# First pair prepared tile by tile, its gate bias product behind its first key product, and expert weights in two buffers behind the third pair's tokens

### What does this kernel compute?

```python
def reference(x, h0, qkv_weight, proj_weight, proj_bias, gate_w, expert_w):
    h = swap(x)                               # two levels, stride 2, 8 taps: 750 -> 192 tokens
    for _ in range(2):
        h = afb1d_low(h, h0)
    h = swap(h)
    z = layernorm(h)
    q, k, v = split(relu(z @ qkv_weight.T))   # 32 heads of 8 channels
    vk = einsum('bnhe,bnhd->bhed', append_ones(v), k)
    o = einsum('bhed,bnhd->bnhe', vk, q)
    h = h + (o[..., :8] / (o[..., 8:] + 1e-15)) @ proj_weight.T + proj_bias
    z = layernorm(h)
    e = argmax(z @ gate_w.T)                  # one of 8 experts for each token
    return h + z + z @ expert_w[e].T
```

### Which lines change?

The first pair's filter is ordered by tiles, and each tile has its own signal, its own copy out of PSUM, flip, and split. The attention weights are split ahead of the first pair's tokens on VectorE, and the first pair's statistics come behind its splits. The gate's weight products run in bank `b0` between the flips of the second and third tile, and the gate's bias product behind the first tile's keys and values; seven of the ten warm-up matmuls around the first pair are left out and three remain. The expert weights get two buffers, both loaded behind the third pair's tokens; the zero rows are stored later. The split of the second half moves from step 2 to step 1 on ScalarE, and each half's split on VectorE becomes two pieces at other places of steps 1 and 2. The identity matrix is loaded ahead of the other constants. The core of the diff:

```diff
...
@@ -176,6 +176,7 @@
         kv_banks = ((b3, b4), (b5, b2), (b6, b7))
+        first_conv, first_flips = (b0, b1, b2), (b5, b6, b7)
         turned, product = (b3, b4), (b5[:, 0:C], b6[:, 0:C])
...
@@ -255,37 +257,37 @@
             sp.dma_start(second[:, :, :], windows(taps[1, :], 2 * GRP, 1).rearrange("m (o k) -> m o k", k=2)).then_inc(S["taps_loaded"], 16)
-            def load(s, a):
+            def load(s, a, between=None):
                 xs = xp[s]
...
                 for b in range(2):
+                    if b and between:
+                        between()
                     sp.dma_start(xb[a][:, NJ * b + 1:NJ * (b + 1), :],
...
                 sp.dma_start(wqkg[k][:, :], wqkgT[k * P:(k + 1) * P, :]).then_inc(S["wqkg_loaded"], 16)
-            load(0, 0)
-            sp.dma_start(consts[:, :], const_c).then_inc(S["const_loaded"], 16)
+            load(0, 0, lambda: sp.dma_start(ident, const_c[:, 0:P]).then_inc(S["ident_loaded"], 16))
+            sp.dma_start(consts[:, P:], const_c[:, P:]).then_inc(S["const_loaded"], 16)
             sp.dma_start(wprojb_sb[:, :, :], wprojb.rearrange("(k p) o -> p k o", p=P)).then_inc(S["wprojb_loaded"], 16)
...
             sp.dma_start(wproj, wprojT.rearrange("(k p) o -> p k o", p=P)).then_inc(S["wproj_loaded"], 16)
-            sp.dma_start(wexp, wexpT[0:P, :]).then_inc(S["wexp_loaded"], 16)
+            def step(s, a):
+                sp.wait_ge(S["conv_done"], s + 2)
+                load(s + 3, 1 - a)
+            step(-1, 1)
+            sp.dma_start(wexp[0], wexpT[0:P, :]).then_inc(wexp_loaded[0], 16)
+            sp.dma_start(wexp[1], wexpT[P:, :]).then_inc(wexp_loaded[1], 16)
+            step(0, 0)
             sp.wait_ge(S["zero_ready"], 1)
...
             sp.dma_start(margins, zero_row[:, :].rearrange("p (a c) -> p a c", a=1).to_broadcast([P, E, ROW])).then_inc(S["margin_stored"], 16)
-            def step(s, a):
-                sp.wait_ge(S["conv_done"], s + 2)
-                load(s + 3, 1 - a)
-            step(-1, 1)
-            step(0, 0)
-            sp.wait_ge(S["wexp_split"], 1)
-            sp.dma_start(wexp, wexpT[P:, :]).then_inc(S["wexp_loaded"], 16)
             with sp.Fori(0, NP // 2 - 2) as i:
...
@@ -386,11 +388,13 @@
                     ins.then_inc(S["hb_ready"], 1)
-                if isinstance(s, int) and s in (0, 1):
-                    pool.wait_ge(S["wexp_loaded"], 16 * (s + 1))
-                    own_channel = wexp.rearrange("p (e c) -> p e c", c=C)[:, :, s * P:(s + 1) * P]
-                    nc.gpsimd.tensor_tensor(own_channel, own_channel, ident.rearrange("p (a c) -> p a c", a=1).to_broadcast([P, E, P]), ALU.add).then_inc(S["wexp_plus"], 1)
+                if isinstance(s, int) and s == 0:
+                    pool.wait_ge(S["ident_loaded"], 16)
+                    for k in range(KC):
+                        pool.wait_ge(wexp_loaded[k], 16)
+                        own_channel = wexp[k].rearrange("p (e c) -> p e c", c=C)[:, :, k * P:(k + 1) * P]
+                        nc.gpsimd.tensor_tensor(own_channel, own_channel, ident.rearrange("p (a c) -> p a c", a=1).to_broadcast([P, E, P]), ALU.add).then_inc(S["wexp_plus"], 1)
             def tile(j, u, turn):
...
@@ -454,13 +458,36 @@
                 if isinstance(s, int) and s == -1:
-                    act.wait_ge(S["centred"], KC)
+                    def first_h(t):
+                        if t < TT - 1:
+                            act.wait_ge(S["conv_part"], t + 1)
+                        else:
+                            act.wait_ge(S["conv_done"], 1)
+                        nc.scalar.activation(h[0][:, t * C:(t + 1) * C], first_conv[t][:, 0:C], ACT.Copy).then_inc(S["h_part" if t < TT - 1 else "h_ready"], 1)
+                    def first_hi(t):
+                        if t < TT - 1:
+                            act.wait_ge(S["t1_part"], t + 1)
+                        else:
+                            act.wait_ge(S["t1_done"], 1)
+                        nc.scalar.activation(xT_hi[0][:, :, t * P:(t + 1) * P], first_flips[t][:, 0:C].rearrange("p (k t) -> p k t", k=KC),
+                                             ACT.Copy).then_inc(S["xT_hi_part" if t < TT - 1 else "xT_hi_ready"], 1)
                     for k in range(KC):
+                        act.wait_ge(S["centred"], k + 1)
                         nc.scalar.activation(wqkg_hi[:, k, :], wqkg[k][:, :], ACT.Copy).then_inc(S["wqkg_hi_ready"], 1)
+                        if k == 0:
+                            first_h(0)
+                    first_hi(0)
+                    first_h(1)
+                    first_h(2)
+                    first_hi(1)
+                    first_hi(2)
                 if isinstance(s, int) and s == 0:
...
                     keys_values_all(s, a)
-                if nxt:
+                if nxt and not (isinstance(s, int) and s == -1):
                     act.wait_ge(S["conv_done"], s + 2)
...
@@ -486,10 +513,10 @@
                     nc.scalar.activation(qT[a][:, 1, :], b3[:, 0:TT * P], ACT.Relu).then_inc(S["q1_ready"], 1)
-                if isinstance(s, int) and s == 2:
+                if isinstance(s, int) and s == 1:
                     experts_hi(1, 0)
                     experts_hi(1, 1)
-                if nxt:
+                if nxt and not (isinstance(s, int) and s == -1):
                     act.wait_ge(S["t1_done"], s + 2)
...
@@ -697,6 +724,12 @@
                 link(nc.vector.tensor_scalar(skip[:, EARLY:TILES], twice[:, :], const("lane"), float(BIG), ALU.is_gt, ALU.mult))
+            def experts_lo(k, part):
+                cols = slice(part * E * C // 2, (part + 1) * E * C // 2)
+                dve.wait_ge(S["wexp_hi_ready"], 2 * k + part + 1)
+                nc.vector.tensor_tensor(wexp_lo[:, k, cols], wexp[k][:, cols], wexp_hi[:, k, cols].bitcast(F32), ALU.subtract)
             def attention_lo(p, b):
...
@@ -710,12 +743,23 @@
                         nc.vector.tensor_tensor(wqkg[k][:, :], wqkg[k][:, :], mean_ps[:, 0:WIDE], ALU.subtract).then_inc(S["centred"], 1)
-                    dve.wait_ge(S["wprojb_loaded"], 16)
-                    nc.vector.tensor_copy(bias_cols[:, :, :], wprojb_sb[:, :, C:].to_broadcast([P, KC, P])).then_inc(S["bias_cols_ready"], 1)
                     for k in range(KC):
...
                         nc.vector.tensor_tensor(wqkg_lo[:, k, :], wqkg[k][:, :], wqkg_hi[:, k, :].bitcast(F32), ALU.subtract).then_inc(S["wqkg_split"], 1)
+                    for t in range(TT):
+                        if t == 1:
+                            dve.wait_ge(S["wprojb_loaded"], 16)
+                            nc.vector.tensor_copy(bias_cols[:, :, :], wprojb_sb[:, :, C:].to_broadcast([P, KC, P])).then_inc(S["bias_cols_ready"], 1)
+                        if t < TT - 1:
+                            dve.wait_ge(S["xT_hi_part"], t + 1)
+                        else:
+                            dve.wait_ge(S["xT_hi_ready"], 1)
+                        nc.vector.tensor_tensor(xT_lo[0][:, :, t * P:(t + 1) * P], first_flips[t][:, 0:C].rearrange("p (k t) -> p k t", k=KC),
+                                                xT_hi[0][:, :, t * P:(t + 1) * P].bitcast(F32), ALU.subtract).then_inc(S["xT_lo_part" if t < TT - 1 else "xT_lo_ready"], 1)
                 if isinstance(s, int) and s == 0:
+                    first_rstd(s, a)
+                    dve.wait_ge(S["gate_done"], 1)
+                    nc.vector.tensor_copy(gate_out[:, :], b0[:, 0:(KC + 1) * E]).then_inc(S["gate_out_ready"], 1)
                     token_scores(s, a)
...
@@ -729,19 +773,18 @@
                     second_rstd_shift(s - 2, a)
-                if isinstance(s, int) and s == -1:
-                    dve.wait_ge(S["gate_done"], 1)
-                    nc.vector.tensor_copy(gate_out[:, :], b7[:, 0:(KC + 1) * E]).then_inc(S["gate_out_ready"], 1)
                 if now and not (isinstance(s, int) and s == 0):
                     token_scores(s, a)
+                if isinstance(s, int) and s == 1:
+                    experts_lo(0, 0)
+                if isinstance(s, int) and s == 2:
+                    experts_lo(1, 0)
                 if old and now:
...
                 if isinstance(s, int) and s == 1:
-                    k = 0
-                    dve.wait_ge(S["wexp_hi_ready"], 2 * (k + 1))
-                    nc.vector.tensor_tensor(wexp_lo[:, k, :], wexp, wexp_hi[:, k, :].bitcast(F32), ALU.subtract).then_inc(S["wexp_split"], 1)
+                    experts_lo(0, 1)
                 if now:
...
@@ -752,8 +795,10 @@
                                             vk[:, :, GRP:].to_broadcast([P, 4, HPG]), ALU.mult).then_inc(S["bd_ready"], 1)
-                if nxt:
+                if nxt and not (isinstance(s, int) and s == -1):
                     first_rstd(s + 1, n)
+                if isinstance(s, int) and s == 2:
+                    experts_lo(1, 1)
                 if old and now and not nxt:
...
@@ -778,10 +823,6 @@
```

(90 more changed lines are left out.)

### What does the profiler show before the change?

How to read it: one execution, slowest core, us unless ns; L and a number is a source line. 1 busy time by engine, 2 the same in 40 slices (tenths; PEclk the granted TensorE clock), 3 DMA queues, 4 the chain that set the end, 5 groups by cost and what they waited for, 6 DMA issues and landing times.

```text
span 197.1 us, 5509 instructions
## 1 busy us (share of the span) xinstructions
PE 172.8 (88%) x1946; PEld 144.5 (73%) x1950; DVE 126.7 (64%) x460; ACT 86.5 (44%) x177; POOL 89.9 (46%) x132
## 2 busy tenths in 40 slices
PE   7987989999999979999999999999998789799500
PEld 4435866996996968898898898886746579698400
DVE  0066149658928965955865955959899978587400
ACT  3042537632771731461461461540446468497000
POOL 8212253007328408308307307314166777777770
PEclk9999999999999999999999999999999999999955
DMA  5999995029922722462002002002443576754210
GB/s 152 346 385 399 248 357 190 5 30 371 366 91 81 230 96 84 113 212 81 0 0 81 0 0 75 9 0 84 127 142 111 163 238 196 222 167 151 81 48 0
DMA packets 22411, 28.24 MB, mean 143 GB/s; under 512 B 2223, under 2 KB 20343, under 8 KB 22136
## 3 DMA queue, kind: packets, MB, share of 16 engines
q1 hardware_dynamic: 19752, 21.65, 35.3%
q0 software_dynamic: 2640, 6.34, 8.7%
HBM read 20.59 MB, written 8.31 MB: 147 GB/s over the span
## 4 chain that ended last, share of the span: by engine, by line
PE 56%; DVE 18%; DMA 8%; issue 6%; ACT 3%; SPq 3%; POOL 2%; POOLq 1%; DVEq 0%; ACTq 0%
PE ps L874 35%; PE ps L850 7%; DMA xb<-sorted_rows 4%; DMA wprojb_sb<-in_wprojb_dram 4%; DVE stats L534 3%; PE ps L1049 3%; PE ps L930 2%; PE ps L912 2%; POOL out_dram L400 2%; PE ps L1019 2%; PE ps L1081 2%; DVE xb L816 1%; DVE xT_lo L808 1%; ACT xT_hi L494 1%; PE ps L827 1%
## 5 line engine op out<-in xcount | busy, mean ns | idle before, releaser
L372 POOL DMA_INDIRECT sorted_rows<-row,pos x24 | 24.1, 1005 | 39.9 <-DVE pos L624 24.3
L400 POOL DMA_INDIRECT out_dram<-xb,token x31 | 30.2, 973 | 9.7 <-issue 7.3
L874 PE MATMUL ps<-wqkg_hi,xT_hi 128*128 128x264 f32 (+1 forms) x96 | 28.5, 297 | 1.4 <-DVE xT_lo L770 1.4
L386 POOL TENSOR_TENSOR hb<-h,bias_bc 128x256 f32<-128x256 f32 x24 | 17.0, 745 | 25.5 <-DVE row L589 14.2
L874 PE MATMUL ps<-wqkg_hi,xT_lo 128*128 128x264 f32 (+1 forms) x96 | 27.1, 282 | 0.0
L874 PE MATMUL ps<-wqkg_lo,xT_hi 128*128 128x264 f32 (+1 forms) x96 | 27.1, 282 | 0.0
L874 PE MATMUL ps<-wexp_hi,xT_hi 128*128 x62 | 20.1, 324 | 2.2 <-DVE xb L816 1.9
L874 PEld LDWEIGHTS ps<-wqkg_hi,xT_hi 128*128 128x128 f32 x96 | 18.1, 188 | 4.5 <-issue 4.5
L518 ACT ACTIVATE sxn<-xb 128x256 f32<-128x256 f32 x31 | 18.4, 594 | 5.1 <-DMA xb<-sorted_rows 5.0
L850 PE MATMUL ps<-xb,filt 128*32 128x256 f32 x320 | 19.5, 382 | 0.9 <-DMA xb<-in_x_dram 0.9
L874 PEld LDWEIGHTS ps<-wqkg_lo,xT_hi 128*128 128x128 f32 x96 | 18.1, 189 | 0.0
(11 more groups left out here) (156 smaller groups left out, 424.5 us busy)
## 6 DMA issues: line engine op xcount, KB each, us to landing
xb<-in_x_dram SPq DMA_DIRECT2D x16, 640.0 KB, 6.9
xb<-sorted_rows SPq DMA_DIRECT2D x31, 129.5 KB, 2.7
xb<-in_x_dram SPq DMA_DIRECT2D x8, 256.0 KB, 4.3
wexp<-in_wexpT_dram SPq DMA_DIRECT2D x2, 1024.0 KB, 7.3
sorted_rows<-zero_row SPq DMA_DIRECT2D x1, 1036.0 KB, 12.6
wqkg<-in_wqkgT_dram SPq DMA_DIRECT2D x2, 388.0 KB, 3.6
out_dram<-xb,token POOLq DMA_INDIRECT x31, 2.7
sorted_rows<-row,pos POOLq DMA_INDIRECT x24
```

What stands on the lines that cost most here:

```text
L372: pool.indirect_dma_start(sorted_rows, bass.IndirectOffsetOnAxis(ap=pos[a][:, t:t + 1], axis=0), row[a][:, t, :], None, bounds_check=E * R ...
L386: ins = nc.gpsimd.tensor_tensor(hb[n][:, t * C:(t + 1) * C], h[n][:, t * C:(t + 1) * C], bias_bc[:, :], ALU.add)
L400: pool.indirect_dma_start(out_rows, bass.IndirectOffsetOnAxis(ap=token[u][:, 0:1], axis=0), y[u], None, bounds_check=NTOK - 1, oob_is_err= ...
L874: ins = nc.tensor.matmul(o, lhsT[l](k), rhs[r](k), start=i == 0, stop=i == len(terms) - 1)
```

### What were the times without the change?

| what | before |
|---|---|
| median of 3 runs | 198.87 us (198.21 to 199.25) |
| profiled execution, its own time | 198.99 us |
| its span in the trace | 197.1 us |
| TensorE (PE) busy | 172.8 us, 88% of the span |
| VectorE (DVE) busy | 126.7 us, 64% |
| GpSimd (POOL) busy | 89.9 us, 46% |
| ScalarE (ACT) busy | 86.5 us, 44% |
| chain of work that ended last | PE 56%, DVE 18%, DMA 8%, issue 6%, ACT 3% |

### What was expected?

The prediction took a chain through all engines to bound the kernel's start, with TensorE nearly full afterwards. First pair 3.2 us plus VectorE's order 1.3 us made 4.5 us: 198.87 becomes 194.4 us, range 192.8 to 196.4.

### Did it help?

The edit saved 1.3% of the run time.

The changed kernel takes 195.59 us (median of four runs, 195.31 to 197.22) where the kernel before takes 198.54 us (median of its four runs beside them): 2.95 us less. The ratio estimated from all of these runs, which is not the quotient of the two medians (0.985), is 0.9868 with a 95% interval of 0.9835 to 0.9900.

A forecast was written before the change was run, and what follows sets the result against it.

The forecast's parts named there:

- forecast 4.5 us: Whole kernel: 3.2 us from the first pair plus 1.3 us from VectorE's order, taking 198.87 to 194.4 us.
- First pair, 3.2 us predicted: First pair: first key product 3.7 us sooner behind the filter, less about 0.5 us for the bias product now behind it.
- 1.8 were predicted: First pair, filter's end to first key product: two flips, gate products and a load wait take 1.8 us, not 5.46.
- the 5.46 us: First pair, filter's end (13.47) to first key product (18.93): laid to copies, flips and splits handling three tiles at once.
- VectorE's order in step 2: Expert weights' 2.29 us split, halved into VectorE's 1.7 us idle ahead of the residual, costs nothing: 16.28 becomes 14.94, gain 1.3 us.
- the expert weights' part costs nothing unless the loads are late: Expert weights land later, ScalarE's 2.00 us split precedes the next pair's copy; late landing would delay TensorE one for one.
- The strongest way to slower: First step: fewer warm-ups halve TensorE's clock, products take some 6 us more, about 200.5 us; chance of slower 0.04.

### Why was the prediction right in direction and range, and where its sum was too large?

The prediction said 194.4 us, 4.5 us less than before, and 192.8 to 196.4; the kernel takes 195.59 us, 2.95 us less than the 198.54 us measured beside it. The main cause of the gain is the one it named: the first key product starts soon behind the first pair's filter (1.19 us, where it was 5.46), and TensorE carries that through the steps. A third of the forecast 4.5 us did not come: about 1.0 us went to a collision that was not in the sum, about 0.4 us is time outside the traced span, and the first pair brought some 0.2 us less by the estimate below.

- **First pair, 3.2 us predicted, about 3.0 measured.** The second pair's filter starts at 19.73 us in place of 23.40, which reads as 3.67 us, but the trace of before had its first tokens later: its filter started at 10.29 us, that of the changed kernel at 9.68. A kernel with the old first pair, except for the order of its splits, had its filter from 9.48 to 12.68; 9.93 us more, as in the kernel before, gives 22.61 for the old form. With only the new first pair the filter started at 9.49 and the second filter at 19.63: 22.61 minus 19.63 is 2.98 us. This is an estimate from single executions: in the kernel with the expert weights' part alone, whose first pair is the old one, the second filter started 10.25 us behind the end of the first (12.94 to 23.19), which would make it 3.3. The parts of the term were off in both directions: 1.19 us from the filter's end to the first key product where 1.8 were predicted, but the filter itself, with copy, flip and three warm-up matmuls between its tiles, ends at 13.49 in place of 12.68 for the same start, which the prediction left out.
- **Why the first key product was late: a reading that was right only in part.** The prediction laid the 5.46 us to copies, flips and splits that each handle three tiles at once. In the trace of before the flips were done at 15.32 us, but ScalarE's split of them started only at 17.00, behind the statistics' square root at 16.79. That one waited for VectorE, which had copied the gate's bias at 13.30, when its load had landed, then split the attention weights until 15.34 and only then begun the statistics. The kernel before with only its flipped tokens split ahead of the statistics took 197.27 us against 198.41 (median of 15 runs of the kernel before on the same chip), and in its trace the second filter follows the first filter's end by 8.68 us in place of 9.93. So some 1.3 us of the 3.0 come from this order. The rest, 1.7 us, is tile-by-tile work together with the bias product behind the first keys and seven warm-up matmuls fewer, which no run took apart; in that kernel the first key product started 0.4 us after its split was done, behind six warm-ups, so by these rows the warm-ups are no more than that.
- **VectorE's order in step 2, 1.3 us predicted, 1.37 measured.** The residuals around it are 14.91 us apart in place of 16.28, as the two pieces fit into time in which VectorE waited for TensorE. With the new first pair and the old split they were 16.31 us apart, with the expert weights' part alone 14.90.
- **The step that failed: that the expert weights' part costs nothing unless the loads are late ("together 4.5 us").** The loads were not late: GpSimd went on from the bias to the weights without a wait at 25.19 us, and ScalarE's next copy waited for the filter just as before. But the second addition now follows the first at once, to 30.03 us, and runs into VectorE's split of the projection weights, which takes 2.15 us in place of 0.68. The attention comes that much later, TensorE waits 0.8 us for it, and of the 3.67 us that the second filter was ahead the residual of step 1 has 2.68 left (41.79 against 44.47): 1.0 us lost. With the second addition held back behind the attention, and all loads unchanged, the split took 0.68 us again, the wait was gone and the residual of step 1 started 0.91 us earlier. That kernel took 194.97 us, its trace was 0.9 us shorter than the changed kernel's; the times alone, 0.6 us apart, would not settle it.
- **The new first pair wants its later tokens sooner.** With the new first pair alone, and the loads in the old order, the kernel took 196.57 us: the third pair's filter, 3.6 us earlier than before, waited 0.56 us for its tokens and took 3.06 us in place of 2.37. In the changed kernel, which loads these tokens ahead of the expert weights and the zero rows, that filter starts at 28.08 us without a wait and takes 2.37; the order of the loads was not tried by itself. With the expert weights' part alone the kernel took 198.05 us. The two gains against those 15 runs of the kernel before, 1.84 and 0.36 us, add up to 2.20, where both together bring 2.82 against the same runs. The 0.6 us between is near what that late filter costs (0.7 us), but it is within the spread of these times.
- **The strongest way to slower did not happen.** The prediction put it at some 6 us, should TensorE's granted clock halve with seven warm-up matmuls fewer. It was 1.00, the upper level, in every stretch up to 58 us.
- **Outside the trace.** The time is 1.8 to 1.9 us above the span in the 15 runs of the kernel before, and 2.2 to 2.3 us in those of the changed kernel. These 0.4 us come on top of the span's sum: 3.0 less 1.0 plus 1.37 is 3.4 us, the spans' medians (196.6 and 193.3 us) are 3.3 us apart, and the time gains 2.95 (2.82 against those 15 runs). Both halves of the change show a part of it (2.0 to 2.1 us in the kernels with one half alone). What it is was not tried.

### What carries over to other kernels?

An engine that was off the path with its work spread out can stand on it once the same work runs in one go: look at what runs beside each moved piece, not only at whether its input is there. When an early stage gets shorter, ask of each later load whether it is still ahead of its use. Compare traces of two kernels from an event behind the first loads: the first filter started at 10.29 us in one execution and at 9.48 in another whose loads and program were the same up to there. When an engine waits, follow the chain back before naming the cause; here the late key product hung in part on the order in ScalarE's and VectorE's programs, which one moved split showed.

### What did the runs show of the hardware?

Some instructions of VectorE and GpSimd shut each other out for their whole length in these traces. The split of the projection weights reads two operands in SBUF; it took 0.68 us with no GpSimd instruction beside it, 2.15 us when it started at 28.42 in an addition that ended at 30.03, and 2.04 us in the kernel with the expert weights' part alone, where it started at 31.82 and the addition ended at 33.31. In both cases it ended some 0.55 us behind the addition. In turn, GpSimd's small update of `row`, starting at 29.99 behind the additions, took 0.68 us in place of 0.23 and ended 0.10 us behind the split. The split of flipped tokens, which has one operand in PSUM, took 0.92 us with or without an addition beside it. The Trainium skill says this of the split in "SBUF — State Buffer", section "Who interferes with whom": a VectorE instruction with two SBUF inputs contends with a GpSimd instruction that reads SBUF, and the port pair that they share is an exclusive lock. The trace agrees, with the 2.15 us against 0.68. A tiny instruction was held up too: VectorE's `eps_std`, on 128x3 elements, took 2.02 us beside the addition in step 0 of the kernel before and 2.07 us beside the first addition of the changed kernel, where in step 1 it takes 0.16 us in both. So the kernel before had one such wait already, and the change added a second behind it.
